# A Mamba layer and an eight-expert layer on one core: the experts' blocks in two parts by token, the routing of the last groups and the first part's last pass set between blocks

### What is the reference?

```python
x = x + layernorm(mamba(layernorm(x)))            # conv, softplus, chunked scan, gate, projection
t = layernorm(x)
probs = softmax(t @ Wg)                           # 8 experts
top_vals, top_idx = top_k(probs, 2); top_vals /= sum(top_vals)
y_e = relu(t @ W1[e] + b1[e]) @ W2[e] + b2[e]     # 128 -> 256 -> 128, all in float32
x = x + layernorm(sum of top_vals * y_e over the two chosen experts)
```

### What does the change do?

The tokens fall into two parts, groups 0 to 10 and groups 11 to 15, each with its own lists in device memory, its own table and its own blocks: 2 x 11 x 512 / 256 + 7 = 51 and 2 x 5 x 512 / 256 + 7 = 27, 78 in all (71 before). The first table is computed in the main loop's last group, and the first part's blocks follow the main loop. What was the routing of the last groups behind the loop is cut into steps (`pe_tail`, `act_tail`, `dve_tail`, `pool_tail`) that each engine runs ahead of its blocks 0 to 10. The first five groups of the last pass are run between blocks, from block 60 on (`dve_last_pass`, `act_last_pass`); the buffers for the loaded pairs lie where the main loop's were, not over the experts' weights. In the last pass the coefficients go from GpSimd to VectorE, and so do the final additions of groups 0 to 10.

```diff
-NBLK = 2 * TOK // BLK + NE - 1
+SPLIT = 11
+HALVES = ((0, SPLIT), (SPLIT, GROUPS))
+BLOCKS = [2 * (b - a) * GT // BLK + NE - 1 for a, b in HALVES]
+NBLK = sum(BLOCKS)
...
-    buckets = nc.dram_tensor("expert_rows", (NE * BUCKET + BLK, ROW), F32).ap()
+    buckets = [nc.dram_tensor(f"expert_rows{n}", (NE * BUCKET + BLK, ROW), F32).ap() for n in range(2)]
...
-        PE.matmul(out_, ones16[0:1, :], base16[0:1, :, :], start=False, stop=True).then_inc(pos_done.sem, 1)
+        mm = PE.matmul(out_, ones16[0:1, :], base16[0:1, :, :], start=False, stop=True)
+        if q + 1 in (SPLIT, GROUPS):
+            mm = PE.matmul(fr.bank("places", q)[:, NE * TG:NE * TG + NE], ones16[:], total16[:, :, TG], start=True,
+                           stop=True, skip_group_check=True)
+        mm.then_inc(pos_done.sem, 1)
...
-        DVE.tensor_copy(count16[:, :, 0:1], total16[:, :, TG:TG + 1]).then_inc(route.sem, 1)
+        if q == SPLIT:
+            DVE.memset(count16[:, :, 0:1], 0.0).then_inc(route.sem, 1)
+        else:
+            DVE.tensor_copy(count16[:, :, 0:1], total16[:, :, TG:TG + 1]).then_inc(route.sem, 1)
...
+            n = half_of(q)
+            DVE.tensor_copy(rows_of[:, n, :], route_bank["places", q][:, NE * TG:NE * TG + NE]
+                            ).then_inc(rows_counted.sem, 1)
+            dve.wait_ge(rows_counted.sem, n + 1)
...
-        PL.indirect_dma_start(buckets, bass.IndirectOffsetOnAxis(row_index[:, k, t:t + 1], 0), xall[:, t, :], None
-                              ).then_inc(scattered, 16)
+        n = half_of(q)
+        PL.indirect_dma_start(buckets[n], bass.IndirectOffsetOnAxis(row_index[:, k, t:t + 1], 0), xall[:, t, :], None
+                              ).then_inc(scattered[n], 16)
...
+        if moe and i in (1, 2):
+            moe.dve_table(dve, 0, i - 1)
...
-        for q in (GROUPS - 2, GROUPS - 1):
-            pe_route_turn(pe, q, fr)
-            pe_route_logits(pe, q, fr)
-            pe_route_places(pe, q, fr)
...
-        act_route_turn(act, GROUPS - 2, fr)
-        act_post(act, G_LAST, 1)
-        act_route_logits(act, GROUPS - 2)
-        for step in range(2):
-            act_ln2(act, G_LAST, step)
-        for step in range(2):
-            act_route_scale(act, GROUPS - 2, step)
-        act_route_turn(act, GROUPS - 1, fr)
-        act_route_logits(act, GROUPS - 1)
-        for step in range(2):
-            act_route_scale(act, GROUPS - 1, step)
...
-        dve_route_index(dve, GROUPS - 3)
-        dve_post2(dve, G_LAST - 1, static)
-        dve_post1(dve, G_LAST, 1, static)
-        dve_post1_stats(dve, G_LAST)
-        dve_route_stats(dve, G_LAST - 1)
-        dve_route_first(dve, G_LAST - 1)
-        dve_post2(dve, G_LAST, static)
-        dve_route_second(dve, G_LAST - 1)
-        dve_route_stats(dve, G_LAST)
-        dve_route_index(dve, G_LAST - 1)
-        dve_route_first(dve, G_LAST)
-        dve_route_second(dve, G_LAST)
-        dve_route_index(dve, G_LAST)
...
+    def pe_tail(pe, step):
+
+        fr = tail_front()
+        if step == 1:
+            pe_route_turn(pe, G_LAST - 1, fr)
+        if step == 2:
+            pe_route_logits(pe, G_LAST - 1, fr)
+        if step == 5:
+            pe_route_places(pe, G_LAST - 1, fr)
+            pe_route_turn(pe, G_LAST, fr)
+        if step == 6:
+            pe_route_logits(pe, G_LAST, fr)
+        if step == 9:
+            pe_route_places(pe, G_LAST, fr)
+
+    def act_tail(act, step):
+
+        fr = tail_front()
+        if step == 0:
+            act_post(act, G_LAST, 1)
+        if step == 1:
+            act_route_turn(act, G_LAST - 1, fr)
+        if step == 2:
+            act_route_logits(act, G_LAST - 1)
+            for k in range(2):
+                act_ln2(act, G_LAST, k)
+        if step == 3:
+            for k in range(2):
+                act_route_scale(act, G_LAST - 1, k)
+        if step == 5:
+            act_route_turn(act, G_LAST, fr)
+        if step == 6:
+            act_route_logits(act, G_LAST)
+            for k in range(2):
+                act_route_scale(act, G_LAST, k)
+
+    def dve_tail(dve, step):
+
+        if step == 0:
+            dve_route_index(dve, GROUPS - 3)
+            dve_post2(dve, G_LAST - 1, static)
+        if step == 1:
+            dve_post1(dve, G_LAST, 1, static)
+            dve_post1_stats(dve, G_LAST)
+        if step == 2:
+            dve_route_stats(dve, G_LAST - 1)
+        if step == 3:
+            dve_post2(dve, G_LAST, static)
+            dve_route_first(dve, G_LAST - 1)
+        if step == 4:
+            dve_route_second(dve, G_LAST - 1)
+        if step == 5:
+            dve_route_stats(dve, G_LAST)
+        if step == 6:
+            dve_route_index(dve, G_LAST - 1)
+        if step == 7:
+            dve_route_first(dve, G_LAST)
+        if step == 8:
+            dve_route_second(dve, G_LAST)
+        if step == 10:
+            dve_route_index(dve, G_LAST)
+
+    def pool_tail(pl, step):
+
+        if step == 0:
+            pool_scatter_group(pl, GROUPS - 4)
+            pool_scatter_group(pl, GROUPS - 3)
+            pool_route_norm(pl, G_LAST - 1)
+        if step == 2:
+            pool_scatter_group(pl, G_LAST - 1)
+            pool_route_norm(pl, G_LAST)
+        if step == 5:
+            pool_scatter_group(pl, G_LAST)
...
-        pool_scatter_group(pl, GROUPS - 4)
-        pool_scatter_group(pl, GROUPS - 3)
-        for q in (GROUPS - 2, GROUPS - 1):
-            pool_route_norm(pl, q)
-            pool_scatter_group(pl, q)
...
-    held = [w1[:].rearrange("p e k h -> p (e k h)").bitcast(F32)[:, n * 2 * GT:(n + 1) * 2 * GT] for n in range(4)]
-    held += [w1f[:].rearrange("p e h -> p (e h)")[:, n * 2 * GT:(n + 1) * 2 * GT] for n in range(2)]
+    held = [att.rows1[:].rearrange("p h l -> p (h l)").bitcast(F32)[:, n * 2 * GT:(n + 1) * 2 * GT] for n in range(4)]
+    held += [att.bt1[:].rearrange("p j l -> p (j l)")[:, n * 2 * GT:(n + 1) * 2 * GT] for n in range(2)]
...
-    def pe_count(pe):
+    def pe_turn_b1(pe):
 
         pe.wait_ge(loaded, LOADS)
-        pe.wait_ge(att.route.sem, att.route.of(att.g_last, 14))
-        PE.transpose(small_bank[:, 2 * NE:2 * NE + NE * FB], b1row[:], ident[0:NE * FB, 0:NE * FB]
-                     ).then_inc(prep_pe.sem, 1)
-        PE.matmul(small_bank[:, 0:NE], att.ones16[:], att.total16[:, :, TG], start=True, stop=True,
-                  skip_group_check=True).then_inc(counted.sem, 1)
-
-    def dve_table(dve):
+        pe.wait_ge(att.m_ready.sem, att.m_ready.of(att.t_last))
+        PE.transpose(banks[3][:, 0:NE * FB], b1row[:], ident[0:NE * FB, 0:NE * FB]).then_inc(prep_pe.sem, 1)
...
+        if part == 0:
+            if n == 0:
+                dve.wait_ge(att.y4_ready.sem, att.y4_ready.of(att.t_last - TG))
+            else:
+                after(0)
+            DVE.tensor_copy(number[:], att.counter[:]).then_inc(table.sem, 1)
+            dve.wait_ge(att.rows_counted.sem, n + 1)
...
+    MIXED_AT = {60 + 3 * g: g for g in range(5)}
+    AMID = len(MIXED_AT)
+
+    def dve_last_pass(dve, step):
+        if step - 4 in MIXED_AT:
+            dve_out(dve, MIXED_AT[step - 4])
+        if step - 2 in MIXED_AT:
+            dve_coef(dve, MIXED_AT[step - 2])
+        if step in MIXED_AT:
+            dve_mix(dve, MIXED_AT[step])
+
+    def act_last_pass(act, step):
+        if step - 3 in MIXED_AT:
+            act_norm(act, MIXED_AT[step - 3])
+        if step - 1 in MIXED_AT:
+            act_root(act, MIXED_AT[step - 1])
...
-        if g >= 1:
-            dve.wait_ge(coef.sem, coef.of(g - 1))
...
+        DVE.tensor_scalar(post[:, g % 3, 1, :], mv[:, :, 0], -1.0, None, ALU.mult).then_inc(spread.sem, 1)
...
-    def pool_coef(pl, g):
-        c = post[:, g % 2]
-        pl.wait_ge(root.sem, root.of(g))
-        if g >= 2:
-            pl.wait_ge(normed.sem, normed.of(g - 2))
-        PL.tensor_tensor(c[:, 2, :], c[:, 0, :], share[:, 2, g * TG:(g + 1) * TG], ALU.mult).then_inc(coef.sem, 1)
-        PL.tensor_scalar(c[:, 1, :], mv[:, :, 0], -1.0, None, ALU.mult).then_inc(coef.sem, 1)
-        pl.wait_ge(coef.sem, coef.of(g, 2))
-        PL.tensor_tensor(c[:, 3, :], c[:, 1, :], c[:, 2, :], ALU.mult).then_inc(coef.sem, 1)
...
+    def dve_coef(dve, g):
+        c = post[:, g % 3]
+        dve.wait_ge(root.sem, root.of(g))
+        DVE.tensor_tensor(c[:, 2, :], c[:, 0, :], share[:, 2, g * TG:(g + 1) * TG], ALU.mult).then_inc(coef.sem, 1)
+        dve.wait_ge(coef.sem, coef.of(g, 1))
+        DVE.tensor_tensor(c[:, 3, :], c[:, 1, :], c[:, 2, :], ALU.mult).then_inc(coef.sem, 1)
...
+    def dve_out(dve, g):
+        dve.wait_ge(normed.sem, normed.of(g))
+        DVE.tensor_tensor(outb[:, g % 3], outb[:, g % 3], xall[:, g * TG:(g + 1) * TG, 0:D], ALU.add
+                          ).then_inc(out_ready.sem, 1)
+
     def pool_out(pl, g):
         pl.wait_ge(normed.sem, normed.of(g))
+        if g == SPLIT:
+            pl.wait_ge(out_ready.sem, out_ready.of(g - 1))
...
```

(210 more changed lines are left out.)

67 lines of the change are left out of this document (23 added, 44 removed).

### What does the profiler show before the change?

One profiled execution on the slowest core, in us unless ns is written; L12 is line 12 of the kernel. 1 busy time (PEld: TensorE's weight loads), 2 busy tenths in 40 slices (PEclk: granted clock), 3 DMA queues, 4 the chain that ended last, 5 costly groups with the idle time before them and its releaser, 6 DMA issues.

```text
span 966.5 us, 23988 instructions
## 1 busy us (share of the span) xinstructions
PE 762.5 (79%) x7431; PEld 631.8 (65%) x7431; DVE 728.0 (75%) x2183; ACT 673.5 (70%) x1561; POOL 588.3 (61%) x877
## 2 busy tenths in 40 slices
PE   4699999999999999999999999875149878786000
PEld 2487887877777777777777778664039777786000
DVE  5677879898998998989989999856427555554275
ACT  4678889878887787878877888442049777674165
POOL 4244434466666676757666666557537777777465
PEclk9899999999999999999999999885559999888555
DMA  7000000000000000000000000131224333332485
GB/s 203 14 2 4 4 3 4 7 17 18 17 15 22 13 18 18 17 18 17 18 18 16 19 16 18 30 115 38 85 73 122 102 102 101 100 106 60 140 243 152
DMA packets 60014, 50.84 MB, mean 53 GB/s; under 512 B 10438, under 2 KB 53729, under 8 KB 59888
## 3 DMA queue, kind: packets, MB, share of 16 engines
q1 hardware_dynamic: 51248, 32.23, 12.4%
q0 software_dynamic: 8640, 17.06, 5.4%
HBM read 25.76 MB, written 23.37 MB: 51 GB/s over the span
## 4 chain that ended last, share of the span: by engine, by line
PE 40%; DVE 17%; issue 14%; POOL 11%; ACT 8%; DMA 6%; SPq 2%; POOLq 0%; DVEq 0%; ACTq 0%
POOL expert_results L1941 8%; PE bank L849 6%; PE bank L646 4%; PE bank L921 4%; PE bank L648 3%; PE bank L647 3%; PE bank L833 3%; DMA expert_results<-moe_y,moe_dest 3%; ACT m L1997 3%; PE bank L835 2%; PE bank L904 2%; DVE mg L1019 2%; PE bank L867 2%; DMA rows<-csplit 2%; DVE xt L759 2%
## 5 line engine op out<-in xcount | busy, mean ns | idle before, releaser
L1941 POOL DMA_INDIRECT expert_results<-moe_y,moe_dest x142 | 140.8, 991 | 58.0 <-issue 39.0
L1282 POOL DMA_INDIRECT expert_rows<-xall,row_index x128 | 140.6, 1099 | 36.1 <-issue 25.1
L1010 POOL TENSOR_TENSOR y<-y,zt 128x256 f32<-128x256 f32 x64 | 47.0, 734 | 136.0 <-issue 83.5
L933 ACT ACTIVATE m<-bank 128x512 f32<-128x512 f32 x128 | 69.3, 593 | 71.8 <-PE bank L835 71.8
L646 PE MATMUL bank<-thi,whi 128*128 128x512 f32 x224 | 105.1, 469 | 8.0 <-ACT bt L687 4.5
L1916 PE MATMUL bank<-moe_w,moe_hid 128*128 x568 | 82.8, 291 | 26.8 <-DVE moe_y L1934 22.2
L1019 DVE TENSOR_TENSOR mg<-bank,m 128x512 f32<-128x512 f32 x128 | 82.4, 686 | 24.2 <-PE bank L849 23.6
L1916 PEld LDWEIGHTS bank<-moe_w,moe_hid 128*128 128x128 f32 x568 | 72.9, 200 | 34.1 <-issue 33.4
L648 PE MATMUL bank<-thi,wlo 128*128 128x512 f32 x224 | 89.6, 400 | 0.0
L647 PE MATMUL bank<-tlo,whi 128*128 128x512 f32 x224 | 89.5, 399 | 0.0
L972 POOL TENSOR_TENSOR ysum<-ysq 128x128 f32<-128x128 f32 x64 | 35.7, 558 | 73.8 <-ACT ysq L956 73.8
(11 more groups left out here) (233 smaller groups left out, 2367.4 us busy)
## 6 DMA issues: line engine op xcount, KB each, us to landing
moe_block_in<-expert_rows SPq DMA_DIRECT2D x71, 132.0 KB
moe_w_parts<-expert_results SPq DMA_DIRECT2D x12, 512.0 KB, 4.2
out_dram<-m SPq DMA_DIRECT2D x16, 256.0 KB, 2.5
expert_results<-moe_y,moe_dest POOLq DMA_INDIRECT x142, 2.3
parts<-csplit SPq DMA_DIRECT2D x128, 4.0 KB
rows<-csplit SPq DMA_DIRECT2D x128, 4.0 KB
expert_rows<-xall,row_index POOLq DMA_INDIRECT x128, 2.4
moe_w<-expert_results SPq DMA_DIRECT2D x4, 512.0 KB, 6.1
```

The costliest lines, as they stand in the source:

```text
L933: SE.activation(m[:, hf * HH:(hf + 1) * HH, :], banks[2 + hf][:].rearrange("p (h l) -> p h l", l=P), ACT.Exp).then_inc(m_ready.sem, 1)
L1282: PL.indirect_dma_start(buckets, bass.IndirectOffsetOnAxis(row_index[:, k, t:t + 1], 0), xall[:, t, :], None).then_inc(scattered, 16)
L1941: PL.indirect_dma_start(back_d, bass.IndirectOffsetOnAxis(dest[:, b % BACK, n:n + 1], 0), yout[:, b % BACK, n, :], None, bounds_check=2 * ...
```

### How long did it take before?

| what | value |
|---|---|
| median of 3 runs | 966.87 us (964.68 to 967.68) |
| the profiled execution, its own time | 968.28 us |
| the profiled execution, its span | 966.5 us |
| busy share of the span: PE, DVE, ACT, POOL | 79%, 75%, 70%, 61% |
| `pool_return` (L1941), 142 indirect DMAs | 140.8 us busy |
| `pool_scatter` (L1282), 128 indirect DMAs | 140.6 us busy |

### What did the forecast say?

The prediction took GpSimd's row of indirect DMAs to bound the kernel behind the main loop. Returns ending at best at 902 us, near 922 with 20 us of idling, plus 30 us of last pass gave 952 us, range 936 to 972.

### Did it help?

Run time went down by 1.6%.

The kernel with the change takes 949.92 us (median of 4 runs, 947.01 to 952.45) where the kernel before took 965.77 us beside it (median of 4, 963.88 to 967.68): a ratio of 0.9835, 95% interval 0.9808 to 0.9862, so 1.4% to 1.9% faster, clear of the noise but under 2%. The profiled execution of the changed kernel took 948.08 us, its span is 946.2 us.

A forecast was written before the change was run, and what follows sets the result against it.

The forecast's parts named there:

- GpSimd's indirect DMAs as the limit of the blocks: Behind the main loop GpSimd's indirect DMAs set the pace: 142 returns 1.28 us apart, 182 of the 190 us.
- 14 more returns at 18 us: In the blocks behind the main loop, seven added blocks (71 to 78) bring 14 returns, 18 us on GpSimd.
- Twenty us of GpSimd's idling during the routing: Groups 14 and 15, routed between blocks, idle GpSimd 20 us; returns end near 922 us, at best 902.
- About 30 us behind the returns: Rest of the last pass after the returns: some 25 us if all six first-part groups are hidden, 36 if half.
- the prediction's own sum for that: Last pass behind the returns, with half of the six remaining first-part groups hidden: 36 us.
- The way to end slower: Queued routing steps idle GpSimd 40 us, six 512 KB loads empty block 63's backlog: 942 + 38 = 980 us; slower 0.16.
- the 0.74 for "faster": Whole kernel: chance given to ending faster, beside same 0.10 and slower 0.16; forecast 952 us, 15 less than 967.

### Why was the prediction right, and where its terms were not?

The prediction was 952 us, the time is 949.92 us. The main cause of the gain is that the last pass is hidden beside the second part's blocks and the last returns: with the whole last pass put back behind all returns, and all else of the change left, the kernel took 977.15 us, 0.9% more than the kernel before. The two kernels with the change differ by 24.3 us in their profiled executions, counted from the last sum that GpSimd forms in the main loop. Of these, 16.6 come from groups 0 to 10 starting when the last block's result is there and not when the last return has landed, and 7.7 from the five groups between blocks (about 14 and 11 us by the ratios over all executions, so the split is rough).

Against this stand three costs. The last pass in its new order, put into the kernel before by itself, made it 0.44% slower (972.26 us): with the coefficients and the additions on VectorE a group took 3.25 us where it had taken 2.96. Two parts with the routing beside blocks cost another 3 us (from the main loop's last sum 313.2 us with the change but its last pass behind all returns, against 310.2 us with the new order alone in the kernel before). The first return starts at 680 us instead of 723, but 14 more returns follow, and in the changed kernel the last one starts 249.3 us behind that sum, against 245.4 before. The sum is 306.2 + 4.0 + 3.0 - 16.6 - 7.7 = 288.9 us behind it, 17.3 less than before. The third cost lies ahead of it and the prediction put it at nothing: the first part's table, now in the main loop's last group, holds that loop up by about 3 us (12.1 us from the 62nd to the 63rd of its 64 sums without the change, 14.9 to 15.6 us with it). That leaves some 14 us, and the medians differ by 15.9.

Point by point:

- GpSimd's indirect DMAs as the limit of the blocks: right up to about block 60; until then VectorE waited 31.1 us (from 740 us on) for returns to free their buffers. Behind it, wrong: with that wait gone, blocks came at VectorE's pace. Without the 14 returns of seven surplus blocks (blocks that hold only spare rows) the last return started 15.7 us earlier and the kernel ended only 6.7 us earlier. VectorE, with groups mixed between blocks, was busy 17.03 of 20 us, and results came 2.74 us apart, against 2.01 us where no group was mixed. GpSimd still issued without a gap to its last return, but the end no longer hung on that.
- 14 more returns at 18 us: right as GpSimd's work. They use up what filling the routing gap gains: with the last pass behind all returns the last return started 247.2 us behind the main loop's last sum, and 244.8 us in the kernel before with the same new order of the last pass.
- Twenty us of GpSimd's idling during the routing, an estimate without a working: mis-sized. It ran 188 DMAs in 249.6 us, so about 7 us were lost. The returns ended near 907.6 us, not 922; 3 us of this is the main loop's earlier end in that execution.
- About 30 us behind the returns: mis-sized the other way, 39.6 us from the last return's start, 38.6 from its end. The five groups of the second part and the drain took 25.4 us from the mixing of group 11 on, what the prediction had given them with their load. But only about half of groups 5 to 10 were done when the last return started (the prediction's own sum for that was 36 us; it took 30): the rest took 8.3 us more, and then came a wait of 5.9 us for the load. A group took 3.25 us and not 2.4 to 3, and the mixing between blocks ate VectorE's lead: the last block's result came 10 us ahead of the last return's start, and 17 us where no group was mixed between blocks. The load that was waited for, that of group 11, stood behind a store in SyncE's order; moved two stores up, the wait was gone and the kernel took 944.28 us.
- The way to end slower, six loads of 512 KB ahead of a block that empty the backlog: the stall was there (ScalarE waited 10.4 us), but GpSimd issued on through it, and with the loads spread the end came only 2.1 us earlier.

So the mechanism held, the last pass under the blocks and the returns. That the total came within 2 us of the forecast is luck: two errors, about 14 us on the end of the returns and about 9 us on what follows, stood against each other. The forecast's gain was 1.6% and the measured one is 1.65%, both under 2%; a reader to whom that is "the same" will find the 0.74 for "faster" too high for the prediction's own sum.

### What carries over to other kernels?

Splitting work to fill a gap costs what the split adds on the engine that sets the pace: here the returns of seven more blocks, 18 us of GpSimd, for a gap that gave back about as much. The gain was in a dependence that the split loosened, a last pass that needs only the first part's results; look there first. Work set between blocks is free only as far as its engine stays under the pace of the limiting one: price it as a new rate for that engine, and after such a change read again which engine sets the end, since a load left behind a store in one queue can then be what is waited for. And when traces are compared from a common event, look also at what the change does ahead of that event.

### What did the runs show of the hardware?

GpSimd's rhythm of issuing indirect DMAs changed little under other traffic. In the changed kernel a return started every 1.31 us on average from 840 to 860 us, at a DMA share of 0.72 and 234 GB/s, and every 1.34 us from 860 to 880 us, at 0.62 and 173 GB/s; single returns took up to 1.48 us from 840 us on, instead of 0.98. In the kernel before, at a share of 0.34 to 0.37, it was 1.30 and 1.29 us.

The main loop ended between 657.3 and 664.5 us in the profiled executions of the six kernels with the change, more than several of the differences looked for, although the code up to the blocks is the same in all six. From the first to the 60th of its 64 sums they agree within 0.5 us (568.3 to 568.8). The first sum came at 51.3 to 55.1 us. From the 60th to the 62nd sum 14.9 us passed in three of them and 18.1 to 18.2 us in the other three; in these TensorE's granted clock averaged 0.83 from 610 to 640 us, with a stretch at 0.50, the lower of its two levels (1.2 of 2.4 GHz), and in the first three 0.95 to 1.00. What made it fall in some executions and not in others was not looked into.
